# A ring of 99 steps in the feed-forward stage, with row tiles loaded by eight DMAs over 128 partitions

## What was changed

The feed-forward stage becomes one ring of 99 steps, the shared expert first. Row tiles lie in four slots and are loaded four steps ahead, each by eight DMAs of 128 KB over all 128 partitions. The buffers of transposed weights, split weights and activations are two each, by the step's parity; `sg` and `a` lie in PSUM. GpSimd subtracts for the up rows and the columns, VectorE for the gate rows; VectorE also applies the routing weight. The loop is unrolled over 44 steps and runs twice, where it was 11 steps. The seven vectors of the mixer are loaded during attention, and attention's semaphores are cleared behind it.

```diff
 def attention_block(...):
                 load_wq(n0, 0, first=True)
+                if b == 0:
+                    load_quietly(sp)
...
+def load_mixer_vectors(sp, t, conv_w, conv_b, A_log, dt_bias, D, norm_w):
+    done = t.vectors_loaded
+    sp.dma_start(t.dtb[:, :], bc(dt_bias.rearrange("(a h) -> a h", a=1), 0, P)).then_inc(done, 16)
+    sp.dma_start(t.alog[:, :], bc(A_log.rearrange("(a h) -> a h", a=1), 0, P)).then_inc(done, 16)
+    sp.dma_start(t.convw[:, :, :], conv_w.rearrange("(i p) o k -> p i (o k)", p=P)).then_inc(done, 16)
+    sp.dma_start(t.convb[:, :], conv_b.rearrange("(i p) -> p i", p=P), allow_slow_non_contiguous=True).then_inc(done, 16)
+    sp.dma_start(t.normw[:, :], norm_w.rearrange("(i p) -> p i", p=P), allow_slow_non_contiguous=True).then_inc(done, 16)
+    for j in range(2):
+        src = bc(D.rearrange("(a i two) -> a two i", a=1, two=2)[:, j, :], 0, HP)
+        sp.dma_start(t.dcol[j * HP:(j + 1) * HP, :], src, allow_slow_non_contiguous=True).then_inc(done, 16)
...
 def mixer_head_block(...):
-            sp.dma_start(m.convw[:, :, :], ...).then_inc(consts, 16)
...
-            sp.dma_start(m.alog[:, :], ...).then_inc(consts, 16)
...
-            dve.wait_ge(consts, 16 * 7)
+            dve.wait_ge(t.vectors_loaded, 16 * 7)
...
-def ffn_load_rows(sp, f, s, src):
-    for a in (0, 2, 1, 3):
-        sp.dma_start(f.nat[a * Q:(a + 1) * Q, s, :, :], src(a)).then_inc(f.rows_loaded[s], 16)
+def ffn_load_rows(sp, f, slot, w1, q, j):
+    blocks = w1.rearrange("e (s o) h -> (e s) o h", s=4)
+    for n in range(8):
+        rows = blocks[bass.ds(q * 8 + n, 1), j * Q:(j + 1) * Q, :].rearrange("b o h -> (b o) h")
+        sp.dma_start(f.nat[:, slot, n, :],
+                     rows.rearrange("o (a h) -> a o h", a=4)).then_inc(f.rows_loaded[slot], 16)
...
+def over_steps(eng, lead, body):
+    for s in range(-lead, SHARED_STEPS - lead):
+        body(At(s))
+    with eng.Fori(0, PAIRS // GROUP) as r:
+        for u in range(GROUP * JB):
+            body(At(SHARED_STEPS - lead + u, r))
+    for s in range(STEPS - lead, STEPS):
+        body(At(s))
...
 def ffn_block(...):
         @block.sync
+            def body(at):
+                new = at.after(NAT)
+                if at.r is None and at.phase < 0 or not has(at, NAT):
+                    return
+                sp.wait_ge(up_turned, at.times(1, 1))
+                ...
+                    ffn_load_rows(sp, f, new.slot, w1, new.pair() - 1, new.j)
+                if new.j % 4 == 0:
+                    ...
+                        sp.wait_ge(cols_turned, at.times(1, -3))
+                        ffn_load_cols(sp, f, new.chunk, w2, new.pair() - 1)
...
         @block.gpsimd
+            def body(at):
+                if has(at, 2):
+                    lo(at.after(2), 1, up_hi, up_lo)
+                if has(at, 1):
+                    lo(at.after(1), 2, cols_hi, cols_lo)
...
         @block.scalar
+            def body(at):
+                if has(at, 2):
+                    hi(at.after(2), 0, gate_turned, gate_hi, gate_filled)
+                if has(at, 0):
+                    act_high(at)
+                if has(at, 2):
+                    hi(at.after(2), 1, up_turned, up_hi, up_filled)
+                if has(at, 1):
+                    silu(at.after(1))
+                    hi(at.after(1), 2, cols_turned, cols_hi, summed)
...
         @block.vector
+            def body(at):
+                if has(at, 0):
+                    weigh(at)
+                if has(at, 2):
+                    turn_rows(at.after(2), 0, gate_lo, gate_turned)
+                    turn_rows(at.after(2), 1, up_lo, up_turned)
+                if has(at, 0):
+                    activate(at)
+                if has(at, 1):
+                    turn_cols(at.after(1))
+                if has(at, 2):
+                    gate_low(at.after(2))
+                if has(at, 0):
+                    act_low(at)
...
         @block.tensor
+            def body(at):
+                if has(at, 1):
+                    gate(at.after(1))
+                    up(at.after(1))
+                if has(at, 0):
+                    add_up(at)
...
-            f.nat = sb("nat", [P, 3, 8, 2 * P])
+            f.nat = sb("nat", [P, NAT, 8, 2 * P])
-            f.wt = sb("wt", [P, 3, DM])
-            f.w_hi = sb("w_hi", [P, 3, 3, DM], F32R)
-            f.w_lo = sb("w_lo", [P, 3, 3, DM], F32R)
+            f.w_hi = sb("w_hi", [P, 2, 3, DM], F32R)
+            f.w_lo = sb("w_lo", [P, 2, 3, DM], F32R)
+            f.a_hi = sb("a_hi", [P, 2, TOK], F32R)
+            f.wt = sb("wt", [P, 2, 3, DM])
```

More of the change, by code:

```diff
@@ L43 @@
 HALF = 512
+QUADS = (0, 2, 1, 3)
 class Chain:
@@ L92, in layernorm_block, with _ @@
     with nc.Block() as block:
+        @block.gpsimd
+        def _(pool):
+            if used_up:
+                pool.sem_clear(range(min(used_up), max(used_up) + 1))
         @block.sync
@@ L678, in load_head_tiles @@
         sp.dma_start(m.head_rows[0:n, w, :], in_proj[r:r + n, :]).then_inc(m.head_tiles[w], 16)
+def load_mixer_vectors(sp, t, conv_w, conv_b, A_log, dt_bias, D, norm_w):
[8 more added lines that the diff above has]
+        sp.dma_start(t.dcol[j * HP:(j + 1) * HP, :], src, allow_slow_non_contiguous=True).then_inc(done, 16)
 def mixer_load_rows(sp, m, in_proj, i, w, s):
-    for a in (0, 2, 1, 3):
+    for a in QUADS:
         src = in_proj[bass.ds(i * P + (0 if w else INTER), P), a * 2 * P:(a + 1) * 2 * P]
@@ L686, in mixer_load_rows, with mixer_head_block @@
                      src.rearrange("(b o) h -> o b h", o=Q)).then_inc(m.rows_loaded[w][s], 16)
-def mixer_head_block(nc, sem, in_proj, conv_w, conv_b, A_log, dt_bias, D, norm_w, t, m):
+def mixer_head_block(nc, sem, in_proj, t, m):
     nat, wh, wl = m.head_nat, m.w_hi, m.w_lo
-    tiles, consts = m.head_tiles, sem("head_consts")
+    tiles = m.head_tiles
     arranged = sem("head_arranged")
@@ L703, in _ @@
         def _(sp):
[L704 to L711, removed]
             for i in range(2):
@@ L747, in _ @@
             act.activation(m.e_dt[:, :, :], m.nabs[:, :, :], ACT.Exp).then_inc(exp_dt, 1)
-            act.activation(m.ea[:, :], m.alog[:, :], ACT.Exp).then_inc(exp_dt, 1)
+            act.wait_ge(t.vectors_loaded, 16 * 7)
+            act.activation(m.ea[:, :], t.alog[:, :], ACT.Exp).then_inc(exp_dt, 1)
             act.wait_ge(w_ready, 1)
@@ L842, with conv @@
 CONV_LINKS = 3 * BATCH
-def conv(dve, chain, base, m, i, done):
+def conv(dve, chain, base, t, m, i, done):
     def col(k):
-        return m.convw[:, bass.ds(i, 1), k:k + 1].rearrange("p a k -> p (a k)")
+        return t.convw[:, bass.ds(i, 1), k:k + 1].rearrange("p a k -> p (a k)")
     for k in range(4):
@@ L1227, in _ @@
                 act.wait_ge(spread, n + 1)
-                act.activation(r.comb[:, 2 * n:2 * n + 2, :], t.bank[n % 4 + 3][:, :].rearrange("p (a s) -> p a s", a=2),
+                act.activation(r.comb[:, 2 * n + 1:2 * n + 3, :], t.bank[n % 4 + 3][:, :].rearrange("p (a s) -> p a s", a=2),
                                ACT.Copy).then_inc(spread_read, 1)
@@ L1319, in ffn_load_rows @@
-def ffn_load_rows(sp, f, s, src):
-    for a in (0, 2, 1, 3):
-        sp.dma_start(f.nat[a * Q:(a + 1) * Q, s, :, :], src(a)).then_inc(f.rows_loaded[s], 16)
[L1324 to L1328, removed]
-def ffn_block(nc, sem, w1, w2, sw1, sw2, out, t, f, comb):
[L1339 to L1355, removed]
+NAT = 4
@@ new lines, with __init__, times, after @@
+GROUP = 4
+SHARED_STEPS = JB
+STEPS = JB * (PAIRS + 1)
+class At:
+    def __init__(self, phase, r=None):
+        self.phase, self.r = phase, r
+        self.par, self.slot = phase % 2, phase % NAT
+        self.j, self.chunk = phase % JB, phase % JB // 4
+    def times(self, per_step, plus):
+        base = per_step * self.phase + plus
+        return base if self.r is None else self.r * (per_step * GROUP * JB) + base
+    def after(self, n):
+        return At(self.phase + n, self.r)
+    def shared(self):
+        return self.r is None and self.phase < SHARED_STEPS
+    def pair(self):
+        n = self.phase // JB
+        return n if self.r is None else self.r * GROUP + n
+    def rows_landed(self):
+        n = 128 * (self.phase // NAT + 1)
+        return n if self.r is None else self.r * (128 * GROUP * JB // NAT) + n
+    def cols_landed(self):
+        n = 64 * (self.phase // JB + 1)
+        return n if self.r is None else self.r * (64 * GROUP) + n
@@ new lines, in over_steps, with has, ffn_load_shared_rows @@
+def over_steps(eng, lead, body):
[6 more added lines that the diff above has]
+        body(At(s))
+def has(at, ahead):
+    return at.r is not None or 0 <= at.phase + ahead < STEPS
+def ffn_load_shared_rows(sp, f, sw1, j):
+    slot = j % NAT
+    for n in range(8):
+        rows = sw1[n * QW + j * Q:n * QW + (j + 1) * Q, :]
+        sp.dma_start(f.nat[:, slot, n, :],
+                     rows.rearrange("o (a h) -> a o h", a=4)).then_inc(f.rows_loaded[slot], 16)
```

(256 more changed lines are left out.)

73 lines of the change are left out of this document (21 added, 52 removed).

## What the kernel has to compute

```python
x = x + xattn(layernorm(x), ctx, mask, Wq, Wk, Wv, Wo)
x = x + mixer(layernorm(x), in_proj, conv_w, conv_b, A_log, dt_bias, D, norm_w, out_proj)
xf = layernorm(x)                                       # 256 tokens
shared = (silu(g) * u) @ shared_w2.T                    # g, u = halves of xf @ shared_w1.T, 2 x 1408 rows
probs = softmax(xf @ gate_w.T); w = top 6 of 16
gate_up = einsum('th,eoh->teo', xf, w1)                 # every expert, 2 x 704 rows of 1024
act = silu(gate_up[..., :704]) * gate_up[..., 704:]
x = x + einsum('te,tei,ehi->th', w, act, w2) + shared
```

## Where the time went without the edit

| what | value |
| --- | --- |
| time, median of 3 runs | 2311.59 us (2307.79 to 2311.98) |
| the profiled execution's own time; its span | 2312.08 us; 2310.4 us |
| busy: TensorE, VectorE, ScalarE, GpSimd | 90%, 68%, 41%, 33% |
| mean granted TensorE clock | 0.962 |
| DMA: bytes, packets | 261.19 MB, 351,532 |
| row tiles of w1 (`f_nat`): DMAs, size, issue to landing | 352 of 256 KB, 5.6 us |
| columns of w2 (`f_nat_c`): DMAs, size, landing | 64 of 512 KB, 11.0 us; 32 of 384 KB, 8.3 us |
| `m_dtb`, last but one of the seven vectors: issue to landing | 36.9 us |
| first to last start of the row transposes (line 1469) | 1392.4 to 2289.6 us |

### One profiled run, no edit

How to read it: one execution, slowest core, us unless ns; L and a number is a source line. 1 busy time by engine, 2 the same in 40 slices (tenths; PEclk the granted TensorE clock), 3 DMA queues, 4 the chain that set the end, 5 groups by cost and what they waited for, 6 DMA issues and landing times. The chain is left out here.

```text
span 2310.4 us, 38212 instructions
## 1 busy us (share of the span) xinstructions
PE 2073.1 (90%) x13302; PEld 1843.3 (80%) x13302; DVE 1563.1 (68%) x2506; ACT 951.4 (41%) x1355; POOL 768.6 (33%) x501
## 2 busy tenths in 40 slices
PE   4999999689999972699999968999999999999998
PEld 4888888578888862678787857888889888888987
DVE  4345445524444451799999957888888888888886
ACT  3445444434444441334343424444444344444443
POOL 1122222022222210466666623333333333333332
PEclk7999999999999986799999988999999999999999
DMA  4121211321212112354445439999899999989994
GB/s 134 45 64 45 73 45 37 105 73 46 64 45 73 36 41 29 103 133 115 134 117 128 109 67 164 172 173 178 159 181 171 174 168 171 181 158 176 175 173 90
DMA packets 351532, 261.19 MB, mean 113 GB/s; under 512 B 68800, under 2 KB 342208, under 8 KB 351488
## 3 DMA queue, kind: packets, MB, share of 16 engines
q1 hardware_dynamic: 351488, 260.62, 53.8%
HBM read 259.51 MB, written 1.05 MB: 113 GB/s over the span
## 5 line engine op out<-in xcount | busy, mean ns | idle before, releaser
L1426 ACT ACTIVATE f_w_hi<-f_wt 128x1024 fp32r<-128x1024 f32 x297 | 315.3, 1061 | 450.4 <-DVE f_wt L1469 388.9
L70 PE MATMUL bank<-t_xn_hi,f_w_hi 128*128 128x256 f32 x1584 | 444.8, 281 | 6.8 <-DVE f_w_lo L1484 6.5
L71 PE MATMUL bank<-t_xn_lo,f_w_hi 128*128 128x256 f32 x1584 | 442.7, 279 | 0.0
L72 PE MATMUL bank<-t_xn_hi,f_w_lo 128*128 128x256 f32 x1584 | 442.5, 279 | 0.0
L1397 POOL TENSOR_TENSOR f_w_lo<-f_wt,f_w_hi 128x1024 fp32r<-128x1024 f32 x99 | 237.8, 2402 | 525.2 <-ACT f_w_hi L1426 525.2
L70 PEld LDWEIGHTS bank<-t_xn_hi,f_w_hi 128*128 128x128 f32 x1584 | 298.8, 189 | 14.8 <-DVE f_w_lo L1484 10.5
L71 PEld LDWEIGHTS bank<-t_xn_lo,f_w_hi 128*128 128x128 f32 x1584 | 298.9, 189 | 3.8
L72 PEld LDWEIGHTS bank<-t_xn_hi,f_w_lo 128*128 128x128 f32 x1584 | 298.7, 189 | 0.0
L1469 DVE STREAM_TRANSPOSE f_wt<-f_nat 128x512 f32<-128x512 f32 x396 | 256.4, 685 | 51.1 <-DMA f_nat<-in_L_ffn_w 35.9
L238 POOL TENSOR_TENSOR a_w_lo<-a_w_nat,a_w_hi 128x2048 fp32r<-128x2048 f32 x32 | 147.6, 4612 | 379.7 <-ACT a_w_hi L289 373.1
L1484 DVE TENSOR_TENSOR f_w_lo<-f_wt,f_w_hi 128x1024 fp32r<-128x1024 f32 x198 | 240.9, 1234 | 3.8 <-ACT f_w_hi L1426 3.0
(11 more groups left out here) (239 smaller groups left out, 4685.1 us busy)
## 6 DMA issues: line engine op xcount, KB each, us to landing
f_nat<-in_L_ffn_w SPq DMA_DIRECT2D x352, 256.0 KB, 5.6
m_nat<-in_L_attn_in_proj_w SPq DMA_DIRECT2D x256, 128.0 KB, 4.2
f_nat_c<-in_L_ffn_w SPq DMA_DIRECT2D x64, 512.0 KB, 11.0
a_w_nat<-in_L_xattn_Wq SPq DMA_DIRECT2D x16, 1024.0 KB, 5.2
a_w_nat<-in_L_xattn_Wo SPq DMA_DIRECT2D x16, 1024.0 KB, 5.0
m_nat_c<-in_L_attn_out_proj_w SPq DMA_DIRECT2D x32, 512.0 KB, 5.4
f_nat_c<-in_L_ffn_w SPq DMA_DIRECT2D x32, 384.0 KB, 8.3
f_nat<-in_L_ffn_shared_w SPq DMA_DIRECT2D x44, 256.0 KB, 6.0
```

What stands on the lines that cost most here:

```text
L70: pe.matmul(out, sh, mh, start=first and i == 0, stop=False)
L71: pe.matmul(out, sh, ml, start=False, stop=False)
L72: mm = pe.matmul(out, sl, mh, start=False, stop=last and i == n - 1)
L1426: act.activation(f.w_hi[:, s, w, :], f.wt[:, w, :], ACT.Copy).then_inc(w_hi_done, 1)
```

## On the chip

Run time went up by 23.2%.

The kernel takes 2844.11 us (median of 4 runs, 2843.24 to 2853.24) where the kernel before took 2310.36 us (median of 4): a ratio of 1.232, 95% interval 1.2292 to 1.2349, so 23% slower.

A forecast was written before the change was run, and what follows sets the result against it. The prediction held the feed-forward stage limited by DMA loads and TensorE together. From 2311.6 us it took 33 us at the mixer's head and 55 us over 99 feed-forward steps, giving 2224 us, between 2190 and 2264 us.

The forecast's parts named there:

- The step that failed: Feed-forward stage: cheaper DMA packets let a step fall from 9.09 to about 8.53 us, 99 x 0.56 = -55 us.
- the sum: Whole kernel: 2311.6 us less 33 at the mixer's head and 55 in the feed-forward stage gives 2224 us.
- The way to end slower that was named: Feed-forward row loads: costlier bytes on full engines; at 150 GB/s a 10.5 us step, near 2410 us; slower given 0.05.
- The ring itself: Feed-forward stage: fourth tile, doubled buffers and a subtraction on GpSimd, with the new row DMAs, forecast together at -55 us.
- TensorE's floor of 8.43: Feed-forward stage: a step with hardly any TensorE wait takes 8.65 us, 0.22 of it a gap, leaving 8.43 us.
- that case: Feed-forward stage: if packets keep their cost, the step stays near 8.74 us and the kernel takes 2245 us.
- a ceiling of 180 GB/s for the loads: Feed-forward stage: DMA engines busy 0.95 at 171 GB/s imply a limit near 180 GB/s, 8.7 us for a step's 1.57 MB.
- The time given for TensorE's floor, 2210 us: Whole kernel: if packets get much cheaper, TensorE's floor sets the feed-forward step and the time is 2210 us.
- The mixer's vectors: Mixer's head: loading them during attention saves about 40 us, delayed attention weights give back some 7; net -33 us.

## Afterwards

### Why the prediction was wrong

Forecast was 2224 us, a gain of 86 us; measured was 2844 us, a loss of 534 us.

**The main cause.** Each new row DMA runs on 4 of the 16 DMA engines, because its pattern on the memory side (`a o h`: 4 pieces of a row, 32 rows, 256 numbers) begins with a dimension of 4. Shown by experiment: with the rows put outermost in the same eight DMAs (`(o a) h`, a dimension of 128, so that the pieces land on other partitions and the products are of rows in another order), the kernel took 2237.4 us; with the row DMAs alone put into the old kernel it took 2792.2 us in place of 2308.1 us; and with each row DMA cut into two whose pattern begins with a dimension of 2, it took 3995.7 us. The packet count shows it too: 792 row DMAs in place of 396 left 3,168 packets fewer, which is 396 x 16 - 792 x 4 completion writes, the small writes by which each engine reports that its part of a DMA is done. The Trainium skill, "DMA: Bandwidth & Descriptors", section "Why a DMA increments its semaphore by 16 and not by 1", says that a DMA uses the largest number of engines up to 16 that divides the slowest dimension (other than size 1) of both its patterns, and that each engine used writes the semaphore once. The traces agree for leading dimensions of 2, 4, 32 and 128: 2, 4, 16 and 16 writes a DMA.

**How it turned into time.** Four engines move a step's 1,024 row pieces at some 50 ns each, 256 per engine: about 13 us, an estimate, and the columns' packets share these engines. TensorE's step is 8.5 us. As the four engines fall behind, SyncE is held at each issue (1.23 us, against 0.32 us for as many DMAs on 16 engines; its queue is 44% of the chain that ended last), VectorE waits 785.7 us for row tiles, and the step is 14.3 us in place of 9.2. Of the 531 us between the two spans, 508 are this slower stage, 20 its later start and 3 its tail. The later start is 33 us of queueing for the first four tiles, less 13 us won ahead of them. In the stage the granted clock went back and forth between full (2.4 GHz) and half (1.2 GHz), 0.84 on average, with TensorE waiting in nearly every step; with the rows outermost TensorE did not wait from 1600 to 1800 us, and the clock was 1.00.

**The step that failed** is "I expect packets to get somewhat cheaper and the step to fall to about 8.53 us". The packets did get cheaper, from 83.5 to 51.4 ns, and the step rose to 14.3 us. What the sum took over unsaid was the number of engines: it turned bytes into time at 16 engines' rate, for a pattern that had changed its outermost dimension from 32 to 4, and the row pieces ran on 4. The new line of code showed that, and the profile of before could not.

**The way to end slower that was named** had the right place and the wrong reason. It said that twice as many row DMAs of half the size cost more per byte, for 2410 us. In the new ring, eight DMAs of 128 KB per tile on 16 engines took 2238.8 us and four of 256 KB 2239.4 us: with TensorE as the limit, the number of DMAs costs nothing here.

**The ring itself** was judged nearly right in size, in part by luck. With each row tile again loaded by four DMAs over 32 partitions, 16 engines each, the step was 8.50 us, where 8.53 was forecast on TensorE's floor of 8.43, and the kernel took 2239.4 us, inside the range given. The stage became 64.6 us shorter between its first and last row transposes, and its tail gave back 7.8 us. But the reason given, cheaper packets, did not hold there: a 1 KB packet took 81.8 ns, where it was 83.5. For that case the prediction had a step of 8.74 us, from a ceiling of 180 GB/s for the loads, and that ceiling was not there: these loads reached 208 GB/s from 1400 to 1500 us, so a busy share of 0.95 at 171 GB/s was no hard limit. Which part of the ring freed TensorE (the fourth tile, the doubled buffers or the second subtraction on GpSimd), no run separates. The time given for TensorE's floor, 2210 us, should by its own terms be 2213 us, which changes nothing.

**The mixer's vectors**, seven small loads moved from the mixer's head into attention, were forecast at -33 us and gave -13 us. The gain in the mixer was right, 37.0 us against 40. The cost in attention was 23.7 us against 7: SyncE's issue of the next key weights stood 22.8 us behind the vectors, and ScalarE waited 19.6 us for them with TensorE behind it. The mis-sized term is this cost: 37 us of packets were put at 7 us, which leaves 30 us of slack to attention's loads, and no row was read for when the next one is needed.

### What to carry to other kernels

When a DMA's shape changes, read the outermost dimension of both sides before any bandwidth: here a dimension of 4 confined each transfer to 4 of 16 engines and cost 607 us against the same DMAs with a dimension of 128. A busy share of the DMA engines far below 1 (0.42), together with long issues on the queue and waits for landings, was the sign that few engines carried the load; the count of 4-byte completion writes tells how many, since each engine used adds one per DMA. A load moved off one critical path lands in another stage's queue, so look there for the next load that is needed.

### What the runs showed of the hardware that was not expected

A 1 KB packet's duration differed with the shape of the DMA that it belonged to (2100 to 2200 us): 83.5 ns in the kernel before, 51.4 ns on four engines, 67.3 ns on 16 engines with 32 partitions per DMA of 128 KB, and 54.8 ns on 16 engines with each DMA over all 128 partitions. Why is not shown. So the busy share can read 1.04 at 187 GB/s in one kernel and 0.80 at 188 GB/s in another that is as fast.

The seven vectors, 181 KB in all, occupied SyncE's queue for 33 us in the mixer's head before (869.0 to 901.7 us, with one issue of 19.3 us) and for 40 us in attention after (44.6 to 84.9 us, with the next load's issue of 22.8 us).
